# A graph-attention and FFN kernel: four buffers for the spread values, one gelu per block with its fp16 rounding on VectorE, and four twelfths of the second FFN product moved

## The chip, the cores and the metric

The kernel runs on one core of a Trainium2 chip. The metric is the device time of one execution in microseconds. TensorE (PE) multiplies matrices, VectorE (DVE), ScalarE (ACT) and GpSimd (POOL) work elementwise, and SyncE's queue (SP) issues all DMAs of this kernel.

## What is computed

128 graphs of 64 nodes with 384 features go through a masked graph attention and then through a block that mixes sparse attention with a cheap path, and ends in an FFN. Cut to what matters here:

```python
def gnn(x, adj):                       # 12 heads of 32
    q, k, v = split(x @ Wq + bq), split(x @ Wk + bk), split(x @ Wv + bv)
    s = einsum('bhqd,bhkd->bhqk', q, k) / sqrt(32) + beta * adj
    probs = softmax(where(adj > 0, s, -9e15))
    return merge(einsum('bhqk,bhkd->bhqd', probs, v))

def ffn_block(x):
    n = ln(x, g1, b1); scores = sigmoid(n @ Wr + br)
    mask = the 15% of the tokens with the lowest scores (10 of 64)
    attn = attention(n) @ Wo + bo
    mix = (n + scores * pooled) @ Wm + bm
    h = x + where(mask, attn, mix)
    n2 = ln(h, g2, b2)
    return h + gelu(n2 @ W1 + bf1) @ W2 + bf2      # 384 -> 1536 -> 384, exact gelu

x = x + gnn(layernorm(x), adj)
x = x + ffn_block(layernorm(x))
```

## The kernel before

The 8192 tokens go in 16 groups of 512: four tiles of 128 tokens, each with two graphs. Every fp32 matrix is kept as an fp16 high half and an fp16 rest, and a product is three matmuls per 128 rows of the contraction (`product`, line 1282). The kernel is written by hand as one instruction stream per engine with semaphores between them; each engine runs its stream in order. The body of group g (line 1423 for TensorE, `both` for the others) holds the attention of group g, its second block, and the FFN of group g-1, whose pieces are put between the steps of group g so that TensorE has work while the other engines prepare its operands. Group 0 has no FFN to feed in ("not fed"), and after group 15 its FFN runs alone.

**First FFN product.** `feed1` (line 1334) makes one of 12 blocks of 128 hidden features: nine matmuls of 512 columns into PSUM bank 6 or 7, in turn. `fill1` puts two blocks ahead of each of the four `scores(t)` and four behind the last (FILL1, line 264). In `feed_hi` (line 648) ScalarE runs gelu twice on a block, once to fp32 (`gel`, two buffers) and once to fp16 (`hT[0]`, "hT_hi"). `feed_lo` (line 516) on GpSimd subtracts one from the other into `hT[1]` ("hT_lo"). TensorE waits for `f1_hi` before it uses a bank again, and ScalarE waits for `f1_lo` before it uses a `gel` buffer again.

**Second FFN product.** `feed2` (line 1343) is one twelfth of one tile's product: three matmuls of 384 columns. There are 48 such parts in a group, and `fill(n)` puts in the next n of them. How many go to which place is the list FILL (line 265); the places touched by the change are FILL[0] (ahead of the first `turn_probs`), [1] (ahead of `weigh(0)`), [3] (ahead of `weigh(2)`), [4] (ahead of `weigh(3)`), [5] (behind `turn_nh(0)`), [13] (behind the Wo product), [16] (behind the four `scatter`), [18] (behind the matmuls with Z, line 1563).

**Softmax and weighing.** VectorE's `shift(t)` (line 1003) adds the mask, takes the maximum and subtracts it; ScalarE's `expo(t)` takes exp. These stand behind all 12 gelu blocks in ScalarE's stream, so that the table of functions is loaded only twice in a group. `turn_probs(t)` transposes, `turned(t)` on ScalarE (high half) and on VectorE (rest, line 1016) copies to SBUF, and `weigh(t)` (line 1481) multiplies with the values. VectorE's `weighted(t)` (line 1022) divides by the sums, GpSimd adds x (`add_x`), VectorE takes the statistics (`x1_stats`), GpSimd makes the reciprocal root, ScalarE normalises (`normed`), and TensorE turns the result (`turn_nh(t)`).

**Spread values.** `weigh` needs the values v of both graphs of a tile in a block layout (`vB`, line 129) that only a DMA can make: `spread_v(t)` (line 441) is four DMAs from `space_v` into buffer t % 2 of two. SyncE sends tiles 0 and 1 in `start_v` at the end of the group before, as soon as v is ready. It sends tile 2 when `weigh(0)` is over and tile 3 when `weigh(1)` is over (line 460), since they go into the same two buffers.

Of the kernel before, what the change touches and what calls it, by code (L numbers as in the profile page):

```python
# [11 lines left out]
P = 128  # L12
# [35 lines left out]
def gnn_ffn_kernel(nc, x, adj, w, consts, out, groups=GROUPS):  # L48
    ctx = ExitStack()
    with ctx:  # L50
# [75 lines left out]
        qT = space_q  # L126
        k_stage = space_k[:, :].bitcast(F16).rearrange("p (h c n) -> p h c n", h=2, c=KC)
        v_stage = space_v[:, :, :].rearrange("p h (t w) -> p h t w", t=TILES)
        vB = sb("vB", [P, 2, 2, 2, 2 * VROW], F16)
        probs = [space_p[:, i * HEADS * NODES:(i + 1) * HEADS * NODES].rearrange("p (h n) -> p h n", n=NODES)  # L130
                 for i in range(TILES)]
        smax = sb("smax", [P, HEADS])
# [111 lines left out]
        def ctx_head(buf, i):  # L244
# [17 lines left out]
        PART = HC // PARTS  # L262

        FILL1 = [2, 2, 2, 2, 4]
        FILL = [8, 4, 0, 4, 3, 5, 1, 0, 3, 3, 6, 5, 2, 0, 0, 0, 1, 0, 1, 2]
        PARAMS_IN = 16 * 17
        POOL_SETUP = 7
        ROWS_IN = 16 * 5
# [2 lines left out]
        names = """const_in params_in vec_ps setup_dve setup_pool w_in0 w_in1 w_in2 w_in3 w_in4  # L271
            w_hi w_lo w_lo_pool wr_hi wr_lo bias_ps v2_bias_set k2_bias_set q2_bias_set m_bias_set o_bias_set
            f1_bias_set rows_in bm_rows same_set ident_set
            x_in adj_in_ stats1 norm1 y_ready t1_ps yT_hi yT_lo k_ps k_hi k_lo v_ps v_hi v_lo vB_in0 vB_in1
            q_ps q_hi q_lo mask0_set ones_set xbv_set qB_clear p2z_clear adj_used s_ps s_read p_shift p_exp
            pt_ps pt_hi pt_lo pv_ps att_ready
            x1_ready stats2 norm2 hid_ready nh_ready t2_ps nT_hi nT_lo v2_ps v2_hi v2_lo
# [1 line left out]
            gat_hi gat_lo pool_hi pool_lo q2_ps q2_set qB_hi qB_lo pw_ps R_lo_set R_hi s2_ps  # L279
            p2_shift p2_exp p2_set pt2_ps p2T_hi p2T_lo cx_ps ctx_hi ctx_lo o_ps A_set A_hi A_lo  # L280
            mix_ps sc_ps mix_read h_ready stats3 norm3 n2_ready t3_ps n2T_hi n2T_lo resid_set
            f1_ps f1_hi f1_lo f2_ps o_ready out_done0 out_done1 out_done2 out_done3 dve_step pool_step x1b_set""".split()
        s = {n: sem(n) for n in names}

        block = ctx.enter_context(nc.Block())
# [114 lines left out]
        @block.sync  # L400
        def _(sp):
            def load_x(g):
                sp.dma_start(xin[:, :, :], of_group(x_v, g)).then_inc(s["x_in"], 16)
                sp.dma_start(adj_in[:, :, :], of_group(adj_v, g)).then_inc(s["adj_in_"], 16)

            def wide(dst, name, rows):
                sp.dma_start(dst, w[name].rearrange("(a n) -> a n", a=1).to_broadcast([rows, dst.shape[1]]))\
                  .then_inc(s["params_in"], 16)

            def load_w(n):  # L410
                name, row, col, _ = LOADS[n]
                before_ = [m for m in range(n) if STAGE_OF[m] == STAGE_OF[n]]
                if before_:
                    sp.wait_ge(*is_split(before_[-1]))
                    if FFN_V <= before_[-1] < FFN_2:
                        sp.wait_ge(s["bias_ps"], biases_done(before_[-1]))
                sp.dma_start(staged(n), w[name][row:row + D, col:col + D].rearrange("(c p) n -> p c n", p=P))\
                  .then_inc(s[f"w_in{STAGE_OF[n]}"], 16)

            load_x(0)  # L420
            sp.dma_start(const[:, :], consts).then_inc(s["const_in"], 16)
            load_w(GNN_V)
            load_w(GNN_K)
            load_w(GNN_Q)
            for n, name in enumerate(VECTORS):
                rows = w[name].rearrange("(c p) -> c p", p=P)
                sp.dma_start(vec_rows[KC * n:KC * n + rows.shape[0], :], rows).then_inc(s["params_in"], 16)
            for dst, name, rows in ((bv_bc, "L0_gnn_bv", P), (bf2_bc, "L0_ffn_bf2", P), (bo_bc, "L0_ffn_bo", SELN),
                                    (bm_bc, "L0_ffn_bm", 96), (beta_bc, "L0_gnn_beta", P), (br_bc, "L0_ffn_br", P)):
                wide(dst[:, :], name, rows)  # L430
            for n in range(FFN_V, FFN_1):
                load_w(n)

            def load_rows():

                sp.wait_ge(s["bm_rows"], 3)
                sp.wait_ge(s["m_bias_set"], 2)
                for i, row in enumerate((RA[0:1, :], A_lo[0:1, :], RA[32:33, :], A_lo[32:33, :], RA[32:33, :])):
                    sp.dma_start(RA[YM + i:YM + i + 1, :], row).then_inc(s["rows_in"], 16)

            def spread_v(t):

                for b in range(2):
                    for e in range(2):
                        sp.dma_start(vB[64 * e:64 * e + 64, t % 2, :, b, e * VROW:(e + 1) * VROW],  # L445
                                     v_stage[64 * b:64 * b + 64, :, t, e * VROW:(e + 1) * VROW])\
                          .then_inc(s[f"vB_in{t % 2}"], 16)

            def start_v(g):
                sp.wait_ge(s["v_lo"], count(g, TILES, TILES))  # L450
                sp.wait_ge(s["ones_set"], count(g, 2, 2))
                spread_v(0)
                spread_v(1)

            def both(g, feed, more):
                first = isinstance(g, int) and g == 0
                if first:
                    load_w(FFN_1)
                    load_w(FFN_1 + 1)
                for t in range(2, TILES):  # L460
                    sp.wait_ge(s["pv_ps"], count(g, TILES, t - 1))
                    spread_v(t)
                if more:

                    sp.wait_ge(s["x1_ready"], count(g, TILES, TILES))
                    load_x(g + 1)
                if first:
                    load_w(FFN_1 + 2)
                    load_w(FFN_1 + 3)
                    load_rows()  # L470
                    for n in range(FFN_2, len(LOADS)):
                        load_w(n)
                if feed:
                    send(g - 1)
                if more:
                    start_v(g + 1)

            def send(f):
                for t in range(TILES):
                    sp.wait_ge(s["o_ready"], count(f, TILES, t + 1))  # L480
                    sp.dma_start(of_group(out_v, f)[:, t, :], resid[:, t, :]).then_inc(s[f"out_done{t}"], 16)

            def first_steps():
                sp.wait_ge(s["setup_pool"], POOL_SETUP)
                start_v(0)

            for_groups(sp, first_steps, both)
            send(groups - 1)
            for t in range(TILES):
                sp.wait_ge(s[f"out_done{t}"], 16 * groups)  # L490
# [136 lines left out]
        def _(act):  # L627
# [20 lines left out]
            def feed_hi(f, m):  # L648

                act.wait_ge(s["f1_ps"], count(f, HC, m + 1))  # L650
                if m >= 2:
                    act.wait_ge(s["f1_lo"], count(f, HC, m - 1))
                act.activation(gel[m % 2], bank(6 + m % 2), ACT.Gelu, bias=bf1[:, m:m + 1])  # L653
                act.activation(hT[0][:, m, :], bank(6 + m % 2), ACT.Gelu, bias=bf1[:, m:m + 1])\  # L654
                   .then_inc(s["f1_hi"], 1)

            def make_y(g):
                for t in range(TILES):
# [183 lines left out]
        def _(dve):  # L842
# [5 lines left out]
            dve.tensor_tensor(ones[:, :], ones[:, :], ident, ALU.add).then_inc(s["setup_dve"], 1)  # L848
            for folded, wide_ in ((ident2, ident), (before2, before), (after2, after)):
                dve.tensor_tensor(folded[:, :], wide_[:, 0:NODES], wide_[:, NODES:P], ALU.add).then_inc(s["same_set"], 1)  # L850

            def prepare_vectors():
                dve.wait_ge(s["vec_ps"], 1)
# [124 lines left out]
            def both(g, feed, more):  # L978
# [68 lines left out]
                def sum_of(t):  # L1047
                    if feed:
                        summed(f, t)

                shift(0)
                shift(1)
                if first:
                    bias_sums(FFN_V)
                shift(2)
                shift(3)
                if first:
                    bias_sums(FFN_M)
                turned(0)
                turned(1)  # L1060
                weighted(0)
# [211 lines left out]
                steps.end()  # L1273

            for_groups(dve, first_steps, both)
            for t in range(TILES):
                summed(groups - 1, t)

# [2 lines left out]
        def _(pe):  # L1281
# [52 lines left out]
            def feed1(f, m):  # L1334
                if m == 0:

                    pe.wait_ge(s["n2T_lo"], count(f, TILES, TILES))
                if m >= 2:
                    pe.wait_ge(s["f1_hi"], count(f, HC, m - 1))
                product(bank(6 + m % 2), lambda c, h: w_1[h][:, c, m * P:(m + 1) * P],  # L1340
                        lambda c, h: n2T[h][:, c], range(KC)).then_inc(s["f1_ps"], 1)

            def feed2(f, t, part):

                if part == 0:
                    if t < 2:
                        pe.wait_ge(s["f1_hi"], count(f, HC, HC - 1 + t))
                    else:
                        pe.wait_ge(s["o_ready"], count(f, TILES, t - 1))
                if t == 0:  # L1350
# [72 lines left out]
            def body(g, feed, more):  # L1423
# [57 lines left out]
                def weigh(t):  # L1481

                    pe.wait_ge(s["pt_lo"], count(g, TILES, t + 1))
                    if t >= 2:
                        pe.wait_ge(s["att_ready"], count(g, TILES, t - 1))
                    pe.wait_ge(s[f"vB_in{t % 2}"], count(g, 128, 64 * (t // 2 + 1)))
                    for a in range(PAIRS):
                        for n, (i, j) in enumerate(((0, 0), (0, 1), (1, 0))):
                            for b in range(2):
                                o = psum[b * NODES:(b + 1) * NODES, PV_BANK[t], a * 2 * VW:(a + 1) * 2 * VW]  # L1490
                                col = slice((b * PAIRS + a) * NODES, (b * PAIRS + a + 1) * NODES)
                                rhs = vB[:, t % 2, j, b, :].rearrange("p (e k) -> p e k", e=2)[:, :, a * VW:(a + 1) * VW]
                                last = pe.matmul(o, pT[t % 2][i][:, col], rhs, start=(n == 0), stop=(n == 2))  # L1493
                    last.then_inc(s["pv_ps"], 1)

# [238 lines left out]
```

## Time and profile before

| | |
|---|---|
| median of 3 runs | 1815.67 us (1811.9 to 1816.84) |
| profiled execution | 1808.79 us, of which the span of the trace is 1807.0 us |
| busy share of the span | PE 96%, DVE 61%, ACT 51%, POOL 40% |
| mean granted clock of TensorE | 0.987 of full speed |
| chain that ended last | PE 90%, SP queue 4%, DVE 2%, DMA 2%, issue 1% |

The middle groups repeat with a period of some 108 us and look alike; the rows below are mostly from group 6, which is the stretch from about 680 to 787 us. Times in a timeline are from the start of the span. A start in a timeline of TensorE is that of the first matmul of a row; matmuls overlap, so a row's duration is longer than the distance to the next one. An idle time in square brackets stands ahead of the instruction of its row, with what ended it.

### The profile page before, as it was taken

What the parts mean: (1) busy time and instruction counts of PE and PEld (TensorE: products, weight loads), DVE (VectorE), ACT (ScalarE), POOL (GpSimd) and SP (SyncE); (2) the same over time, 40 slices, a digit from 0 to 9 for tenths busy, and PEclk for the clock granted to TensorE, in tenths of its full rate; (3) what the DMA queues carried; (4) which work ended last, traced back from release to release, by engine and by line L of the source; (5) the groups of instructions that cost most, each with busy time, mean ns of one, the idle gap of its engine ahead of it and who ended that gap; (6) DMA issues with size and microseconds to landing.
All of it is one profiled execution on the core that took longest, in us unless ns stands there. A gap on an engine that the chain in (4) does not pass through costs nothing.

```text
span 1807.0 us, 47408 instructions
## 1 busy us (share of the span) xinstructions
PE 1741.4 (96%) x18873; PEld 1014.4 (56%) x18873; DVE 1110.9 (61%) x3191; ACT 926.7 (51%) x1681; POOL 727.7 (40%) x992
## 2 busy tenths in 40 slices
PE   6789999999999999999999999999999999999989
PEld 3554655656455565655656465565655656465554
DVE  6775765747656574765747566574765757476550
ACT  4546455454554546455454555546455454545532
POOL 3234444444343433434444433443434343433422
PEclk9879999999999999999999999999999999999989
DMA  5310101001010100101001010100101000010000
GB/s 167 84 40 11 40 20 35 24 12 35 16 40 20 36 14 12 40 21 35 24 11 35 16 40 20 35 17 13 36 21 40 20 22 24 16 40 19 15 14 18
DMA packets 70797, 54.05 MB, mean 30 GB/s; under 512 B 47418, under 2 KB 70548, under 8 KB 70548
## 3 DMA queue, kind: packets, MB, share of 16 engines
q1 hardware_dynamic: 70548, 50.60, 9.9%
q8 instruction: 172, 2.82, 0.7%
q14 instruction: 77, 0.63, 0.1%
HBM read 25.01 MB, written 12.58 MB: 21 GB/s over the span
## 4 chain that ended last, share of the span: by engine, by line
PE 90%; SPq 4%; DVE 2%; DMA 2%; issue 1%; ACT 0%; POOL 0%; DVEq 0%; ACTq 0%
PE psum L1289 51%; PE psum L1355 18%; PE psum L1603 5%; SPq L445 4%; PE psum L1466 2%; DMA vB<-space_v 2%; PE psum L1592 2%; PE psum L1371 2%; PE psum L1493 1%; PE psum L1297 1%; PE psum L1645 1%; PE psum L1477 1%; PE psum L1618 1%; PE psum L1326 1%; PE psum L1564 1%; PE psum L1636 1%
## 5 line engine op out<-in xcount | busy, mean ns | idle before, releaser
L519 POOL TENSOR_TENSOR hT_lo<-space_g,hT_hi 128x512 f16<-128x512 f32 x192 | 221.8, 1155 | 355.0 <-ACT hT_hi L654 355.0
L1289 PE MATMUL psum<-space_n,w_hi 128*128 128x512 f16 x1152 | 344.6, 381 | 1.8 <-DVE space_n L945 1.6
L1355 PE MATMUL psum<-w_hi,hT_hi 128*128 128x384 f16 x768 | 251.0, 327 | 0.0
L1355 PE MATMUL psum<-w_hi,hT_lo 128*128 128x384 f16 x768 | 250.3, 326 | 0.6 <-issue 0.3
L1355 PE MATMUL psum<-w_lo,hT_hi 128*128 128x384 f16 x768 | 250.3, 326 | 0.0
L511 POOL TENSOR_TENSOR rstd<-ve,minus_half 128x1 f32<-128x1 f32 (+1 forms) x192 | 116.3, 606 | 324.7 <-DVE neg_mean L927 322.4
L653 ACT ACTIVATE space_g<-psum,vecs 128x512 f32<-128x512 f32 x192 | 131.9, 687 | 170.6 <-PE psum L1289 170.4
L1289 PE MATMUL psum<-space_n,w_lo 128*128 128x512 f16 x576 | 218.9, 380 | 0.0
L1289 PEld LDWEIGHTS psum<-space_n,w_hi 128*128 128x128 f16 x1152 | 107.7, 98 | 127.3 <-issue 3.3
L1018 DVE TENSOR_TENSOR space_u<-psum,space_u 128x768 f16<-128x768 f32 x64 | 59.5, 950 | 152.5 <-ACT space_u L719 152.4
L1009 DVE TENSOR_TENSOR space_p<-psum,mask 128x768 f32<-128x768 f32 x64 | 61.3, 958 | 127.5 <-PE psum L1466 127.5
L573 POOL TENSOR_TENSOR x<-x,xin 128x384 f32<-128x384 f32 x64 | 63.9, 999 | 174.4 <-DVE x L1029 174.4
L1289 PE MATMUL psum<-w_v_hi,space_t_hi 128*128 128x384 f16 (+1 forms) x384 | 128.0, 333 | 2.6 <-DVE space_t_lo L945 2.1
L654 ACT ACTIVATE hT_hi<-psum,vecs 128x512 f16<-128x512 f32 x192 | 130.4, 679 | 0.0
L1289 PE MATMUL psum<-w_v_lo,space_t_hi 128*128 128x384 f16 (+1 forms) x384 | 127.0, 331 | 0.0
L1289 PE MATMUL psum<-w_v_hi,space_t_lo 128*128 128x384 f16 (+1 forms) x384 | 126.9, 331 | 0.0
L1289 PE MATMUL psum<-space_t_hi,w_qk_hi 128*128 128x512 f16 x288 | 109.3, 380 | 0.0
L1289 PE MATMUL psum<-space_t_lo,w_qk_hi 128*128 128x512 f16 x288 | 109.2, 379 | 0.0
L1289 PE MATMUL psum<-space_t_hi,w_qk_lo 128*128 128x512 f16 x288 | 109.2, 379 | 0.0
L1355 PEld LDWEIGHTS psum<-w_hi,hT_hi 128*128 128x128 f16 x768 | 75.0, 98 | 58.0 <-issue 11.7
L1355 PEld LDWEIGHTS psum<-w_hi,hT_lo 128*128 128x128 f16 x768 | 75.1, 98 | 49.8
L1355 PEld LDWEIGHTS psum<-w_lo,hT_hi 128*128 128x128 f16 x768 | 75.2, 98 | 45.0
(257 smaller groups left out, 3987.9 us busy)
## 6 DMA issues: line engine op xcount, KB each, us to landing
vB<-space_v SPq DMA_DIRECT2D x256, 49.5 KB, 2.0
xin<-x_dram SPq DMA_DIRECT2D x16, 768.0 KB, 4.9
out_dram<-resid SPq DMA_DIRECT2D x64, 192.0 KB, 1.9
hT_hi<-L_ffn_W_dram SPq DMA_DIRECT2D x4, 576.0 KB, 4.0
adj_in<-adj_dram SPq DMA_DIRECT2D x16, 128.0 KB, 4.7
hT_lo<-L_ffn_W_dram SPq DMA_DIRECT2D x3, 576.0 KB, 3.9
hT_hi<-L_gnn_Wv_dram SPq DMA_DIRECT2D x1, 576.0 KB, 5.9
hT_hi<-L_gnn_Wk_dram SPq DMA_DIRECT2D x1, 576.0 KB, 7.0
```

Of the source, the lines that this page charges most:

```text
L445: sp.dma_start(vB[64 * e:64 * e + 64, t % 2, :, b, e * VROW:(e + 1) * VROW], v_stage[64 * b:64 * b + 64, :, t, e * VROW:(e + 1) * VROW])\
L511: steps.done(pl.tensor_tensor(rstd[:, t, :], ve[:, t, :], minus_half[:, 0:n], ALU.pow))
L519: pl.tensor_tensor(hT[1][:, m, :], gel[m % 2][:, :], hT[0][:, m, :], ALU.subtract)\
L573: pl.tensor_tensor(x1[:, t, :], att[:, t, :], xin[:, t, :], ALU.add).then_inc(s["x1_ready"], 1)
L653: act.activation(gel[m % 2], bank(6 + m % 2), ACT.Gelu, bias=bf1[:, m:m + 1])
L654: act.activation(hT[0][:, m, :], bank(6 + m % 2), ACT.Gelu, bias=bf1[:, m:m + 1])\
L1009: dve.tensor_tensor(by_bank, sc, allowed, ALU.add).then_inc(s["s_read"], 1)
L1018: dve.tensor_tensor(pT[t % 2][1].rearrange("p (b n) -> p b n", b=2), banks(PT_BANK[t], 2)[:, :, 0:D], pT[t % 2][0].rearrange("p (b n) -> p ...
L1289: last = pe.matmul(o, lhs(k, a), rhs(k, b), start=(n == 0), stop=(n == total_ - 1))
L1355: last = pe.matmul(bank(6 + t % 2, width=D), hT[a][:, m, t * P:(t + 1) * P], w_2[b][:, m, :], start=(n == 0), stop=(n == 3 * HC - 1))
L1371: last = pe.transpose(psum[:, o[b], col:col + NODES], src[own, t + n, c * P:(c + 1) * P], ident[own, own])
L1603: last = pe.matmul(bank(MIX_BANK[t], width=D), nT[a][:, c, tok], w_m[b][:, c, :], start=(n == 0), stop=(n == 3 * KC - 1))
```

## The change

`vB` gets four buffers instead of two, each with a semaphore of its own, and all 16 spreading DMAs of a group go out in `start_v`; the two waits for `pv_ps` in SyncE's stream are gone. ScalarE runs gelu once per block, to fp32. A new `feed_round` on VectorE copies the fp32 buffer to fp16 (`hT[0]`) and signals `f1_hi`, which GpSimd still waits for. TensorE waits for the new `f1_gel` of ScalarE instead of `f1_hi`. VectorE's copies stand two ahead of each `shift(t)`, and four between `shift(3)` and `turned(0)`. Of the 48 parts, FILL[0], [1], [3] and [4] lose one each, and [5], [13], [16] and [18] get one each.

```diff
-        vB = sb("vB", [P, 2, 2, 2, 2 * VROW], F16)
+        vB = sb("vB", [P, TILES, 2, 2, 2 * VROW], F16)
...
-        FILL = [8, 4, 0, 4, 3, 5, 1, 0, 3, 3, 6, 5, 2, 0, 0, 0, 1, 0, 1, 2]
+        FILL = [7, 3, 0, 3, 2, 6, 1, 0, 3, 3, 6, 5, 2, 1, 0, 0, 2, 0, 2, 2]
...
-                        sp.dma_start(vB[64 * e:64 * e + 64, t % 2, :, b, e * VROW:(e + 1) * VROW],
+                        sp.dma_start(vB[64 * e:64 * e + 64, t, :, b, e * VROW:(e + 1) * VROW],
                                      v_stage[64 * b:64 * b + 64, :, t, e * VROW:(e + 1) * VROW])\
-                          .then_inc(s[f"vB_in{t % 2}"], 16)
+                          .then_inc(s[f"vB_in{t}"], 16)
...
             def start_v(g):
                 sp.wait_ge(s["v_lo"], count(g, TILES, TILES))
                 sp.wait_ge(s["ones_set"], count(g, 2, 2))
-                spread_v(0)
-                spread_v(1)
+                for t in range(TILES):
+                    spread_v(t)
...
-                for t in range(2, TILES):
-                    sp.wait_ge(s["pv_ps"], count(g, TILES, t - 1))
-                    spread_v(t)
...
-                act.activation(gel[m % 2], bank(6 + m % 2), ACT.Gelu, bias=bf1[:, m:m + 1])
-                act.activation(hT[0][:, m, :], bank(6 + m % 2), ACT.Gelu, bias=bf1[:, m:m + 1])\
-                   .then_inc(s["f1_hi"], 1)
+                act.activation(gel[m % 2], bank(6 + m % 2), ACT.Gelu, bias=bf1[:, m:m + 1])\
+                   .then_inc(s["f1_gel"], 1)
...
+            def feed_round(f, m):
+                dve.wait_ge(s["f1_gel"], count(f, HC, m + 1))
+                dve.tensor_copy(hT[0][:, m, :], gel[m % 2]).then_inc(s["f1_hi"], 1)
...
+                rounded(0, 1)
                 shift(0)
+                rounded(2, 3)
                 shift(1)
                 if first:
                     bias_sums(FFN_V)
+                rounded(4, 5)
                 shift(2)
+                rounded(6, 7)
                 shift(3)
                 if first:
                     bias_sums(FFN_M)
+                rounded(8, 9, 10, 11)
                 turned(0)
...
+            for m in range(HC):
+                feed_round(groups - 1, m)
             for t in range(TILES):
                 summed(groups - 1, t)
...
-                    pe.wait_ge(s["f1_hi"], count(f, HC, m - 1))
+                    pe.wait_ge(s["f1_gel"], count(f, HC, m - 1))
...
-                        pe.wait_ge(s["f1_hi"], count(f, HC, HC - 1 + t))
+                        pe.wait_ge(s["f1_gel"], count(f, HC, HC - 1 + t))
...
-                    pe.wait_ge(s[f"vB_in{t % 2}"], count(g, 128, 64 * (t // 2 + 1)))
+                    pe.wait_ge(s[f"vB_in{t}"], count(g, 64, 64))
```

## Rows read from the trace of the kernel before

**Rows 1.** The page's table of engines: busy time, share of the span, instructions.
```profile
PE 1741.4 (96%) x18873; PEld 1014.4 (56%) x18873; DVE 1110.9 (61%) x3191; ACT 926.7 (51%) x1681; POOL 727.7 (40%) x992
```

**Rows 2.** Waits of TensorE over the span: total us, times, longest.
```profile
PE psum L1493 <- DMA vB<-space_v: 21.6, 25, 1.8
```

**Rows 3.** Chain of waits, group 6: start, us, what.
```profile
714.78 3.90 PE psum L1355 x24
...
722.49 0.59 SPq L445
...
727.12 2.63 DMA vB<-space_v
```

**Rows 4.** Timeline of TensorE, group 6: start, us, line, out<-in, count.
```profile
718.35 0.33 PE L1355 MATMUL psum<-w_hi,hT_lo 128*128 128x384 f16 x1
718.61 1.09 PE L1477 MATMUL psum<-const,space_p 64*128 64x64 f32 x24
...
726.14 0.33 PE L1355 MATMUL psum<-w_hi,hT_lo 128*128 128x384 f16 x1
726.53 0.76 PE L1493 MATMUL psum<-vB,space_u 128*64 128x66 f16 x36
...
728.54 0.33 PE L1355 MATMUL psum<-w_hi,hT_lo 128*128 128x384 f16 x1
729.88 0.76 PE L1493 MATMUL psum<-vB,space_u 128*64 128x66 f16 x36 [1.02 <-DMA vB<-space_v]
...
733.40 0.49 PE L1297 MATMUL psum<-const,space_n 128*128 128x128 f32 x3
```

**Rows 5.** Timeline of TensorE, group 0, which is not fed.
```profile
63.56 0.76 PE L1493 MATMUL psum<-vB,space_u 128*64 128x66 f16 x36 [1.34 <-DMA vB<-space_v]
66.15 1.21 PE L1493 MATMUL psum<-vB,space_u 128*64 128x66 f16 x36 [1.82 <-DMA vB<-space_v]
```

**Rows 6.** Timeline of ScalarE, group 6: last gelu, table, first two exps, first normed tile.
```profile
714.82 0.69 ACT L653 ACTIVATE space_g<-psum,vecs 128x512 f32<-128x512 f32 x1 [0.68 <-PE psum L1289]
...
716.10 1.28 ACT L715 ACT_TABLE_LOAD   x1
717.39 1.58 ACT L715 ACTIVATE space_p<-space_p 128x768 f32<-128x768 f32 x2
...
727.57 0.71 ACT L725 ACTIVATE space_n<-x,nmr,rstd 128x384 f32<-128x384 f32 x1 [2.55 <-POOL nmr L513]
```

**Rows 7.** Timeline of VectorE, group 6: the last shift, and turned(3).
```profile
706.97 0.96 DVE L1009 TENSOR_TENSOR space_p<-psum,mask 128x768 f32<-128x768 f32 x1 [1.75 <-PE psum L1466]
...
726.40 0.95 DVE L1018 TENSOR_TENSOR space_u<-psum,space_u 128x768 f16<-128x768 f32 x1
```

**Rows 8.** The page's costliest groups: the subtraction and the second gelu.
```profile
L519 POOL TENSOR_TENSOR hT_lo<-space_g,hT_hi 128x512 f16<-128x512 f32 x192 | 221.8, 1155 | 355.0 <-ACT hT_hi L654 355.0
...
L654 ACT ACTIVATE hT_hi<-psum,vecs 128x512 f16<-128x512 f32 x192 | 130.4, 679 | 0.0
```

**Rows 9.** VectorE, single lines: ns min/median/max, first and last start, shapes.
```profile
L1158 DVE CAST Y<-Z x1: 195/195/195, 755.5 to 755.5; 128x80 f16<-128x80 f32 x1
...
L859 DVE COPY space_g<-vecs x1: 546/546/546, 20.9 to 20.9; 128x384 f32<-128x384 f32 x1
...
L909 DVE TENSOR_TENSOR w_lo<-hT_lo,w_hi x3: 549/551/551, 141.0 to 141.9; 128x384 f16<-128x384 f32 x3
L909 DVE TENSOR_TENSOR w_lo<-hT_hi,w_hi x3: 1261/1262/1268, 142.4 to 144.7; 128x384 f16<-128x384 f32 x3
```

**Rows 10.** Timeline of GpSimd, group 0, in the stretch of the last of those rows.
```profile
141.94 3.65 POOL L531 TENSOR_TENSOR w_lo<-hT_hi,w_hi 128x384 f16<-128x384 f32 x3 [1.80 <-ACT w_hi L641]
```

**Rows 11.** Timeline of SyncE's queue, end of group 6: the eight DMAs of tiles 0 and 1.
```profile
786.09 5.16 SPq L445 DMA_DIRECT2D vB<-space_v  x8
```

**Rows 12.** Timeline of TensorE, last group, behind its FILL[16].
```profile
1749.79 0.90 PE L1371 MATMUL psum<-const,space_n 64*128 64x64 f32 x12 [3.48 <-ACT space_n L823]
```

**Rows 13.** Groups by line and shape: GpSimd's one memset of vB.
```profile
L558 POOL MEMSET vB<- 128x3168 f16 x1 | 3.0, 3006 | 0.0
```

More of the change, by code:

```diff
@@ L273, in gnn_ffn_kernel @@
             f1_bias_set rows_in bm_rows same_set ident_set
-            x_in adj_in_ stats1 norm1 y_ready t1_ps yT_hi yT_lo k_ps k_hi k_lo v_ps v_hi v_lo vB_in0 vB_in1
+            x_in adj_in_ stats1 norm1 y_ready t1_ps yT_hi yT_lo k_ps k_hi k_lo v_ps v_hi v_lo vB_in0 vB_in1 vB_in2 vB_in3
             q_ps q_hi q_lo mask0_set ones_set xbv_set qB_clear p2z_clear adj_used s_ps s_read p_shift p_exp
@@ L281, in gnn_ffn_kernel @@
             mix_ps sc_ps mix_read h_ready stats3 norm3 n2_ready t3_ps n2T_hi n2T_lo resid_set
-            f1_ps f1_hi f1_lo f2_ps o_ready out_done0 out_done1 out_done2 out_done3 dve_step pool_step x1b_set""".split()
+            f1_ps f1_gel f1_hi f1_lo f2_ps o_ready out_done0 out_done1 out_done2 out_done3 dve_step pool_step x1b_set""".split()
         s = {n: sem(n) for n in names}
@@ L1049, in sum_of, with rounded @@
                         summed(f, t)
+                def rounded(*blocks):
+                    if feed:
+                        for m in blocks:
+                            feed_round(f, m)
+                rounded(0, 1)
                 shift(0)
+                rounded(2, 3)
                 shift(1)
@@ L1491, in weigh @@
                                 col = slice((b * PAIRS + a) * NODES, (b * PAIRS + a + 1) * NODES)
-                                rhs = vB[:, t % 2, j, b, :].rearrange("p (e k) -> p e k", e=2)[:, :, a * VW:(a + 1) * VW]
+                                rhs = vB[:, t, j, b, :].rearrange("p (e k) -> p e k", e=2)[:, :, a * VW:(a + 1) * VW]
                                 last = pe.matmul(o, pT[t % 2][i][:, col], rhs, start=(n == 0), stop=(n == 2))
```

## The prediction, made before the changed kernel was run

> **What bounds the kernel now.** I read the table of engines first: TensorE is busy for 96% of the span [rows 1], so a change pays where it shortens TensorE's own stream or one of its waits, and this change leaves all of TensorE's matmuls in. Then the waits of TensorE: the largest is at line 1493, `weigh`, for the DMAs that spread v, 21.6 us in 25 waits [rows 2]. Then the chain of waits in a middle group: behind `weigh(1)` it leaves TensorE, runs through SyncE's eight issues from 722.49 and a transfer that lands from 727.12 to 729.75 [rows 3], and comes back at `weigh(3)`. The reader is to see that the wait is made by program order: SyncE may send tiles 2 and 3 only when `weigh(0)` and `weigh(1)` have freed the two buffers. The middle groups show no other idle time of TensorE worth a row.
>
> **Four buffers.** Undisturbed, the next step starts 0.26 after the start of the last matmul of a part (718.35 to 718.61). `weigh(2)` starts 0.39 behind it and `weigh(3)` 1.34 [rows 4], so group 6 loses 0.13 + 1.08 = 1.21 us, where the rows' idle time shows 1.02: each wait costs about 0.06 more than its idle time. Over the span: 21.6 less group 0's 1.34 and 1.82 [rows 5] is 18.4 in 23 waits, and 23 x 0.06 = 1.4 on top gives 19.8 us in the 15 fed groups, 1.32 each. All of that can go, for v is there in time: SyncE takes 5.16 us for eight DMAs from 786.09 [rows 11], so sixteen take 10.3, and with the 2.6 of the landing [rows 3] tile 3 is there at about 799. The next group's `weigh(3)` comes some 108 us behind 729.88, at 838. Nothing but a load of x that is due tens of us later stands behind those DMAs on SyncE. GpSimd clears vB once, at the start, in 3.0 us [rows 13]; that becomes 6.0, and GpSimd's result is first asked for at `add_x(0)` of group 0, around 60 us. I cost it at nothing.
>
> **What is late next.** A part takes 3.90 / 8 = 0.49 us [rows 3]. `weigh(3)` loses four parts ahead of it, so TensorE asks for it at 728.54 + 0.26 - 0.13 - 4 x 0.49 = 726.71. What it needs besides v is VectorE's `turned(3)`, which starts at 726.40 and takes 0.95 [rows 7]. VectorE is busy without a gap from the division behind `weigh(1)` on, and `weigh(1)` comes two parts earlier, so this ends at 727.35 - 0.98 = 726.37: 0.3 to spare. Then `turn_nh(0)`, at 726.71 + 0.70 = 727.41, needs the normed tile 0: 727.57 + 0.71 = 728.28 [rows 6], also on that chain, so 727.30. That is 0.1 to spare, about the length of a handoff, so I take 0.05 lost per group. The sixth part at FILL[5] then covers the chain of tile 1. Gain per fed group: 1.32 - 0.05 = 1.27, and 15 x 1.27 = 19.0 us.
>
> **One gelu instead of two.** 192 times 679 ns [rows 8], 130 us of ScalarE, 8.1 per group, on an engine that is busy half the time. It is worth something in one place. The last gelu to fp32 starts at 714.82, the fp16 one ends at 716.10, then come a table load of 1.28 and two exps of 0.79 [rows 6], so exp(0) ends at 718.18 and exp(1) at 718.97. FILL[0] has one part less, so TensorE asks for them at 718.61 - 0.49 = 718.12 and, a transposed tile later, at 718.64 [rows 4]. With two gelus both would come late, by 0.1 and 0.3. With one, the load starts at about 715.5 and exp(1) ends at 718.4. So this pays for the part taken from FILL[0] and adds nothing of its own.
>
> **The copy on VectorE.** No row has a dense 128x512 copy from fp32 to fp16. The nearest below is the cast of 80 columns, 195 ns; the nearest above is the copy of 384 columns from a broadcast source, 546 ns, which scales to 0.73; the subtraction of 384 columns takes 1.26 where GpSimd runs its own subtractions, against 0.55 where it doesn't [rows 9, 10]. I take 0.4, by the dense cast, and keep 0.2 to 1.26. VectorE idles 1.75 us ahead of each shift [rows 7] and gets two copies there, so copies of up to 0.87 don't make it fall behind. The odd copy must wait for its gelu and so pushes the shift back by 0.5; the shifts' results are asked for 4 us later by the next `scores` and, for the last, by an exp at 716.8, where VectorE was done by 709.9. The four copies behind `shift(3)` stand ahead of `turned(0)`; the last one follows the gelu that ends at 715.5 and is done by 716, and `turned(0)` has nothing to read before 719.5. GpSimd's subtraction moves from behind ScalarE to behind VectorE, and its last one ends at about 717.4; its half is asked for by the twelfth part, behind the transposed tiles. TensorE no longer waits for `f1_hi` but for the first gelu, 0.68 earlier. All of it is hidden: 0.
>
> A stretched copy is the rule that speaks against this change. The rows show it: three subtractions of VectorE and three of GpSimd that read SBUF take 3.65 us together and stretch each of VectorE's from 0.55 to 1.26 [rows 9, 10]. The Trainium skill, "SBUF — State Buffer", section "SBUF: two separate sides", says that GpSimd and VectorE share a pair of ports as an exclusive lock, and that a copy in a two-port mode takes it too, where the other engine fully blocks. By that rule the copies meet GpSimd's subtraction here. A copy held up by the whole of it would take 0.4 + 1.155 [rows 8]; only the odd copy of a pair can meet one, and the pair then still fits into 1.75 us, so the sum stays. If both stretch it is rival A.
>
> **The moved parts.** Four are taken where the stall was and four are put where TensorE has no idle time, so in the middle groups their time, 1.95 us, only moves. In the last group no next group is fed in, and the part added at FILL[16] lies in front of a wait of 3.48 us [rows 12], so its 0.49 is hidden once. The others (`scatter`, rows set) get more cover and gain at most 0.05.
>
> **Group 0** waits 3.2 us for v [rows 5], but has no parts for cover, and the same chain of VectorE follows at once: I give it 0.5, between 0 and 1.5.
>
> **The sum.** 19.0 + 0.5 + 0.5 = 20.0 us off the profiled execution: 1808.79 - 20.0 = 1788.8. The median of the runs lies 0.38% above that execution, so by the same ratio 1788.8 x 1815.67 / 1808.79 = **1795.6 us**.
>
> **Rivals.** *A: the copies turn slow, and the kernel too.* Every copy takes the 1.26 us of the stretched subtraction. Then VectorE falls behind by 2 x 1.26 - 1.75 = 0.77 per tile, and `shift(3)` ends at 709.9 + 1.26 + 3 x 0.77 = 713.5. The copy of block 8 (1.26), GpSimd's subtraction (1.16) and then gelu of block 10 (0.69), with 0.15 for handoffs, end at 716.8; only then is bank 6 free, and the second product would have begun at 714.7. That is 2.1 per group, 31 in 15 groups, less the 20 gained: 1827. Each 0.1 us of copy counts eight times in that sum, so the wait appears from a copy of 1.0 and eats the gain from 1.17. For it: the stretched rows. Against it: GpSimd is busy with it for 2 x 1.155 of each 4.69 us, and the next subtraction can't start before the copy is done. 5%.
> *B: the chain behind `weigh(1)` takes over.* My spare times are 0.3 and 0.1 us, all shifts are by rows of one group, and four parts are gone in front. If handoffs or a held copy cost 0.5 more in each fed group, the gain is 20.0 - 7.5 = 12.5: about 1803. 20%.
> *C: the stall only moves.* The waits of TensorE for v turn into waits for `turned(3)`, for the exps and for `turn_nh` almost whole, as each of these moves with TensorE only in part, and 1.0 to 1.3 per group come back: a gain of 0 to 5, about 1813. Against it: the shifts worked out above. 8%.
> *D: more than the sum*: the 19.8 whole, 1.5 in group 0, 0.5 and 0.8 from cover: 22.6 and 1793; it lies in the forecast's own spread.
>
> **How the numbers follow.** Forecast 67% with D inside it, B 20%, C 8%, A 5%. The range holds the forecast and B: its upper end, 1808, is a gain of 7.6, between B and C; its lower end, 1789, is D's 1793 less the 4 us by which the lowest run before lies under the median. A measurement of this kernel can tell about 0.3% from no change, which is 5.4 us: faster means below 1810.2. The forecast, B and a little of C are there: 0.88. Most of C is within it, 0.07; A gives 0.05.
>
> **What would show it.** In the changed trace: no wait of TensorE for vB, a period of the middle groups 1.3 us shorter, the dense copy at about 0.4 us, no idle of TensorE over 0.1 ahead of `weigh(3)` and `turn_nh(0)`, no wait for the exps, and the first part behind the twelfth block without a gap. A copy above 1.0, a gap there, or idle time at line 1297 behind `weigh(3)` would prove me wrong.

## The result and the profile after

The changed kernel took 1782.32 us (median of 4 runs, 1782.09 to 1784.83), the kernel before 1814.05 on the same chip (4 runs, 1811.9 to 1816.84): ratio 0.9827, interval 0.9809 to 0.9846. In a second measurement on another chip they took 1783.76 and 1811.45, ratio 0.9846 (0.9832 to 0.986). The forecast was 1795.6 with a lower end of 1789: the direction was right, the time lies 13.3 us below it and under the range.

The page of the kernel after, its length, its table of engines and its chain by engine:

```profile
span 1780.3 us, 47520 instructions
...
PE 1731.7 (97%) x18873; PEld 1015.2 (57%) x18873; DVE 1180.8 (66%) x3383; ACT 818.6 (46%) x1489; POOL 729.1 (41%) x992
...
PE 92%; DVE 3%; POOL 2%; issue 1%; ACT 1%; DMA 0%; POOLq 0%; SPq 0%; DVEq 0%; ACTq 0%
```

Against [rows 1], ScalarE lost the second gelu and VectorE took on 83 us of copies. The span fell from 1807.0 to 1780.3, by 26.7. The groups by line and shape show the roundings and what stands beside them:

```profile
L516 POOL TENSOR_TENSOR hT_lo<-space_g,hT_hi 128x512 f16<-128x512 f32 x192 | 221.9, 1156 | 358.4 <-DVE hT_hi L851 358.4
L650 ACT ACTIVATE space_g<-psum,vecs 128x512 f32<-128x512 f32 x192 | 131.9, 687 | 274.2 <-PE psum L1302 273.9
L851 DVE CAST hT_hi<-space_g 128x512 f16<-128x512 f32 x192 | 83.0, 432 | 172.5 <-ACT space_g L650 172.5
```

The copy takes 432 ns, 0.4 as taken, and GpSimd's subtraction 1156 where it took 1155 [rows 8]. Among TensorE's waits none for vB is left. Of those that answer to [rows 2], these two belong to the change (total us, times, longest):

```profile
PE psum L1310 <- ACT space_n L721: 5.0, 15, 1.5
...
PE psum L1506 <- DVE space_u L1019: 2.4, 2, 1.3
```

The second is group 0, where `weigh` now waits for VectorE in place of v. The first is the wait for the normed tile at `turn_nh`, one short piece per group. The timeline of TensorE in group 5, the last `weigh` and the turn behind it, shows one. In the kernel before the same turn has none (group 6, behind the last `weigh` of [rows 4]); before, then after:

```profile
730.58 0.55 PE L1297 MATMUL psum<-const,space_n 128*128 128x128 f32 x3
```

```profile
609.71 0.76 PE L1506 MATMUL psum<-vB,space_u 128*64 128x66 f16 x36
610.68 0.52 PE L1310 MATMUL psum<-const,space_n 128*128 128x128 f32 x3 [0.21 <-ACT space_n L721]
```

**Where the 26.7 us came from.** I cut each trace at the first `scores` of group 0, of group 1 and of the last group, and read the busy time of each stretch. Before (columns: stretch, its length, then each engine's busy time with its instructions, the granted clock, the DMA share and rate):

```profile
38.30:152.60 114.30, 95.64 (x1085) 65.01 (x1091) 85.74 (x236) 56.58 (x112) 38.10 (x56) 0.84 0.21 58
152.60:1662.20 1509.60, 1490.88 (x16403) 862.72 (x16407) 943.74 (x2730) 790.75 (x1428) 626.84 (x855) 1.00 0.09 25
1662.20:1807.00 144.80, 132.72 (x1288) 75.72 (x1287) 57.71 (x164) 60.88 (x106) 49.07 (x56) 0.96 0.05 15
```

After:

```profile
37.30:150.90 113.60, 95.35 (x1077) 64.08 (x1077) 86.81 (x237) 55.97 (x111) 38.08 (x56) 0.83 0.22 59
150.90:1636.50 1485.60, 1482.20 (x16402) 864.86 (x16402) 1004.43 (x2898) 696.35 (x1260) 626.31 (x855) 1.00 0.10 26
1636.50:1780.30 143.80, 132.82 (x1288) 75.64 (x1287) 66.77 (x187) 47.78 (x83) 48.94 (x56) 0.96 0.04 12
```

Group 0 gave 0.7 us (0.6 by the starts to a hundredth, 114.26 and 113.65), the fourteen groups in the middle 24.0, the last group with its tail 1.0, and the part ahead of the first `scores` 1.0 (37.3 for 38.3; the repeated run of the changed kernel has 38.3, so this one is spread and no gain). The middle row holds the lesson of this case. The reader is to compare the first pair of numbers: TensorE's idle time there fell from 1509.60 - 1490.88 = 18.7 us to 3.4, which is 15.3. The stretch shrank by 24.0. The other 8.7 us came out of *busy* time, with the same 16,400 matmuls at the same clock. A matmul's row is longer than its turn in the stream, as two of them in the timeline show, 0.33 us long and 0.16 apart:

```profile
598.21 0.33 PE L1368 MATMUL psum<-w_hi,hT_lo 128*128 128x384 f16 x1
598.37 0.33 PE L1368 MATMUL psum<-w_hi,hT_hi 128*128 128x384 f16 x1
```

So a stall of up to some 0.2 us (0.33 - 0.16 = 0.17 in these rows) ends inside the row ahead of it, shows no idle time, and is counted as work.

So I took the ledger from *starts* alone: the mean distance between the starts of two steps of TensorE, over groups 1 to 14. The period went from 107.83 to 106.11 us, and one part is 0.49.

| step, per group | before | after | after, less the parts moved | gain |
|---|---|---|---|---|
| turned probs 0 to `weigh(0)` | 3.08 | 2.55 | 3.04 | 0.04 |
| turned probs 2 to `weigh(2)` | 3.24 | 2.10 | 2.59 | 0.65 |
| `weigh(2)` to `weigh(3)` | 3.14 | 1.78 | 2.27 | 0.87 |
| `weigh(3)` to `turn_nh(0)` | 0.70 | 0.96 | 0.96 | -0.26 |
| `turn_nh(0)` to `turn_nh(1)` | 2.82 | 3.28 | 2.79 | 0.03 |
| Z to the turned rows (FILL[18]) and on to `s2` | 7.20 | 7.46 | 6.97 | 0.23 |
| `scatter` to the turned n2 (FILL[16]) | 10.09 | 10.33 | 9.84 | 0.25 |
| the rest | | | | -0.09 |
| sum | | | | 1.72 |

### The profile page after: what moved, and what is told of

It is laid out like the page before. It is cut to its first block, busy times and chain, and to the rows that moved or that the text cites. A ratio compares the mean times of both kernels' runs of the same rounds, so it can differ in the third digit from the quotient of the medians.

```text
span 1780.3 us, 47520 instructions
## 1 busy us (share of the span) xinstructions
PE 1731.7 (97%) x18873; PEld 1015.2 (57%) x18873; DVE 1180.8 (66%) x3383; ACT 818.6 (46%) x1489; POOL 729.1 (41%) x992
## 3 DMA queue, kind: packets, MB, share of 16 engines
q8 instruction: 172, 2.82, 0.7%
## 4 chain that ended last, share of the span: by engine, by line
PE 92%; DVE 3%; POOL 2%; issue 1%; ACT 1%; DMA 0%; POOLq 0%; SPq 0%; DVEq 0%; ACTq 0%
PE psum L1302 52%; PE psum L1368 19%; PE psum L1616 5%; PE psum L1479 3%; PE psum L1605 2%; PE psum L1384 2%; PE psum L1506 2%; PE psum L1490 1%; PE psum L1310 1%; PE psum L1658 1%; PE psum L1631 1%; POOL x L570 1%; PE psum L1577 1%; PE psum L1649 1%; PE psum L1339 1%
## 5 line engine op out<-in xcount | busy, mean ns | idle before, releaser
L516 POOL TENSOR_TENSOR hT_lo<-space_g,hT_hi 128x512 f16<-128x512 f32 x192 | 221.9, 1156 | 358.4 <-DVE hT_hi L851 358.4
L851 DVE CAST hT_hi<-space_g 128x512 f16<-128x512 f32 x192 | 83.0, 432 | 172.5 <-ACT space_g L650 172.5
L1302 PEld LDWEIGHTS psum<-space_n,w_lo 128*128 128x128 f16 x576 | 56.6, 98 | 68.7 <-issue 1.1
```

The lines of the kernel that those rows point to most:

```text
L516: pl.tensor_tensor(hT[1][:, m, :], gel[m % 2][:, :], hT[0][:, m, :], ALU.subtract)\
L851: dve.tensor_copy(hT[0][:, m, :], gel[m % 2]).then_inc(s["f1_hi"], 1)
L1302: last = pe.matmul(o, lhs(k, a), rhs(k, b), start=(n == 0), stop=(n == total_ - 1))
```

## The experiments

Periods below are this mean over groups 1 to 14. The kernels were measured in three sets, each on one chip with the kernel before beside them, whose medians were 1811.31, 1810.45 and 1811.45 us.

**The kernel before, once more.** Does its stall vary between executions? No edit.

> The kernel before, unchanged, profiled once more. Theory V: SyncE's issues and the landings vary from execution to execution, and with two buffers that variation enters TensorE's stream, so the times of this kernel lie between 1808 and 1817 and a slower execution shows more wait of TensorE for vB (26 us in an execution of 1814), with everything else alike. Rival: the spread of the times has another cause, and the wait for vB stays at 21.6 us whatever the time.

1810.97 us, ratio 0.9996 (0.9987 to 1.0006). Its waits of TensorE begin with

```profile
PE psum L1493 <- DMA vB<-space_v: 25.3, 29, 1.8
```

where [rows 2] have 21.6 in 25: the same kernel, with 3.7 us more in this wait and a span 2.4 us longer (1809.4). The wait does vary between executions, and of the two the one that I forecast from had the smaller one. But it isn't all of the difference. The period is 107.91, so the fourteen middle groups account for 1.2 us of the 2.4. Another 0.9 stands in the first FFN product behind the last group, 25.99 us for 25.05, at a granted clock of 0.90 for 0.93.

**The buffers alone.** The kernel before, with

```diff
-        vB = sb("vB", [P, 2, 2, 2, 2 * VROW], F16)
+        vB = sb("vB", [P, TILES, 2, 2, 2 * VROW], F16)
...
-                spread_v(0)
-                spread_v(1)
+                for t in range(TILES):
+                    spread_v(t)
```

> The four buffers alone, with two gelus and the old FILL. Theory T1: the buffers give back the stall (1.32 us a group and no wait at turn_nh(0), 20 us in all), and the rest of the measured gain comes from the moved parts, so this is 1785 to 1787, some 4 us above the changed kernel. Rival T2: the whole gain is the buffers', because the DMAs in the middle of the stream cost TensorE more than its idle time showed: then it is 1780 to 1782. Rival T3: the gelu gives a large part: then it is above 1792.

1789.28 us, ratio 0.9876 (0.986 to 0.9893), period 106.43. That is above all of T1's 1785 to 1787; the period alone, 0.32 per group above the changed kernel, gives the 4 to 5 us that T1 expected, and the last section has what came on top. No wait for vB is left; the distances to `weigh(2)` and `weigh(3)` fell by 0.58 and 0.88, 1.46 together. That is the price of the stall, where the prediction had 1.32 and the idle time alone 18.4 / 15 = 1.23. Four buffers by themselves are 81% of the gain in the period (1.40 of 1.72).

**Two buffers in the changed kernel.**

```diff
-        vB = sb("vB", [P, TILES, 2, 2, 2 * VROW], F16)
+        vB = sb("vB", [P, 2, 2, 2, 2 * VROW], F16)
```

with SyncE's waits of the kernel before.

> The changed kernel with two buffers again: gelu once and the new FILL stay. Theory T1: the chain of SyncE hangs on weigh(0) and weigh(1), which come 1.0 us earlier, but TensorE asks for weigh(3) 2 us earlier still, so the stall grows from 1.4 to some 3.9 us a group: a period of 108.6 us, 1818 to 1824, slower than the kernel before. Rival: the stall is the same 1.4 and the moved parts and the gelu keep their gains: 1803 to 1806.

1821.48 us, ratio 1.0071 (1.0052 to 1.0091), period 108.49. Its waits of TensorE begin with

```profile
PE psum L1509 <- DMA vB<-space_v: 40.6, 31, 2.9
```

The time and the period came as T1 had them, the stall didn't: `weigh(2)` and `weigh(3)` together come 2.69 us later than without it, not 3.9, where the kernel before loses 1.46 in the same way. That fits parts taken from in front which had been cover for that chain; the other two parts of the change without the buffers are worse than neither.

**The old FILL in the changed kernel.**

```diff
-        FILL = [7, 3, 0, 3, 2, 6, 1, 0, 3, 3, 6, 5, 2, 1, 0, 0, 2, 0, 2, 2]
+        FILL = [8, 4, 0, 4, 3, 5, 1, 0, 3, 3, 6, 5, 2, 0, 0, 0, 1, 0, 1, 2]
```

> The changed kernel with the old FILL list. T1: two stalls of 0.23 (behind the matmuls with Z) and 0.26 (between the first two value products) that the new list covers come back, and the wait of 0.28 at turn_nh(0) goes: 0.2 a group, 3 us slower than the changed kernel, 1785. Rival: the moved parts only move their time, as predicted, and the time is 1778 to 1782.

1785.14 us, ratio 0.9853 (0.9837 to 0.9869), period 106.23. Against the buffers alone the one gelu is worth 0.20 per group here (the stretches ahead of `weigh(0)` and `weigh(2)` are 0.13 and 0.08 shorter), and moving the parts another 0.12. T1 had 0.2 for the latter: its time of 1785 came, its size per group didn't.

**Two gelus in the changed kernel.**

```diff
-                act.activation(gel[m % 2], bank(6 + m % 2), ACT.Gelu, bias=bf1[:, m:m + 1])\
-                   .then_inc(s["f1_gel"], 1)
+                act.activation(gel[m % 2], bank(6 + m % 2), ACT.Gelu, bias=bf1[:, m:m + 1])
+                act.activation(hT[0][:, m, :], bank(6 + m % 2), ACT.Gelu, bias=bf1[:, m:m + 1])\
+                   .then_inc(s["f1_hi"], 1)
```

> The changed kernel with gelu twice on ScalarE again and no copy on VectorE. The prediction's step: the exps come late by 0.1 and 0.3 for the transposes, because FILL[0] has one part less: 0.3 a group, 1786 to 1788, with TensorE's second transposed tile waiting for exp. Rival: the chain of TensorE is not touched by the gelu and the time is 1782; or it is worth over 0.6 a group, 1791 or more.

1792.96 us, ratio 0.9898 (0.9882 to 0.9915), period 106.67, 0.56 above the changed kernel. That is nearly double the 0.3 of the prediction's step, and the time lies in the rival's range of 1791 or more, though 0.56 is under its 0.6 (the last section has the rest). One of its waits of TensorE, and ScalarE's timeline at the end of a group's gelus:

```profile
PE psum L1489 <- ACT space_p L712: 3.0, 16, 0.2
```

```profile
602.81 0.69 ACT L650 ACTIVATE space_g<-psum,vecs 128x512 f32<-128x512 f32 x1 [0.68 <-PE psum L1301]
603.40 0.68 ACT L651 ACTIVATE hT_hi<-psum,vecs 128x512 f16<-128x512 f32 x1
604.10 1.28 ACT L712 ACT_TABLE_LOAD   x1
605.39 1.58 ACT L712 ACTIVATE space_p<-space_p 128x768 f32<-128x768 f32 x2
```

The second gelu stands between the first and the table load, and the turned probabilities wait for the exps, as forecast for this shape. The idle time is 3.0 / 16 = 0.2 per group; by starts it is 0.26 at each of the first two turns, 0.53 together.

**One part from FILL[18] back to FILL[8]**, and **one from FILL[16] back to FILL[10]**, each alone in the changed kernel:

```diff
-        FILL = [7, 3, 0, 3, 2, 6, 1, 0, 3, 3, 6, 5, 2, 1, 0, 0, 2, 0, 2, 2]
+        FILL = [7, 3, 0, 3, 2, 6, 1, 0, 4, 3, 6, 5, 2, 1, 0, 0, 2, 0, 1, 2]
```

```diff
-        FILL = [7, 3, 0, 3, 2, 6, 1, 0, 3, 3, 6, 5, 2, 1, 0, 0, 2, 0, 2, 2]
+        FILL = [7, 3, 0, 3, 2, 6, 1, 0, 3, 3, 7, 5, 2, 1, 0, 0, 1, 0, 2, 2]
```

> The changed kernel with the part of FILL[18] moved on to FILL[8]. T1: the wait for the rows, hidden under the modelled end of the matmuls, comes back: 0.17 to 0.23 a group, 3 us in the span, all of it between the matmuls with Z and the Q product. Rival, my prediction: at most 0.05 a group, under 1 us.

> The changed kernel with the part of FILL[16] moved to FILL[10]. T1: the wait between the first two value products comes back, 0.25 a group, and the last group loses the 0.49 that was hidden there: 4 us. Rival, my prediction: 0 in the middle groups and 0.5 in the last.

1786.27 us (0.987, 0.9853 to 0.9884; period 106.32) and 1788.63 (0.9881, 0.9864 to 0.9897; period 106.39): 0.21 and 0.28 per group lost, about as T1 had them, though neither place shows idle time before or after. In the second, the stretch of the last group from its first `scores` to `scatter` took the 0.49 more that T1 and the prediction had (80.82 for 80.34 us). The chain of waits shows what the parts cover. Before, from Z to the turned rows, and behind `scatter`:

```profile
748.32 0.78 PE psum L1564 x8
749.10 0.59 PE psum L1355 x3
749.70 0.01 issue
749.70 0.55 PE psum L1571 x3
...
776.43 0.49 PE psum L1355 x3
776.92 1.46 PE psum L1289 x9
778.39 6.57 PE psum L1289 x36
```

After:

```profile
522.89 0.78 PE psum L1577 x8
523.67 1.08 PE psum L1368 x6
524.75 0.33 PE psum L1584 x3
...
551.76 0.98 PE psum L1368 x6
552.74 7.79 PE psum L1302 x45
```

One part of three matmuls came in at each place and costs 0.49. But 0.59 + 0.01 + 0.55 = 1.15 became 1.08 + 0.33 = 1.41, and 0.49 + 8.03 = 8.52 became 0.98 + 7.79 = 8.77: about 0.25 more each. The other half filled a stall that had no idle time of its own: the three turns had taken 0.55 for 0.33, and the 45 matmuls behind `scatter` 1.46 + 6.57 = 8.03 for 7.79.

**One part from FILL[5] to FILL[4]**, in the changed kernel:

```diff
-        FILL = [7, 3, 0, 3, 2, 6, 1, 0, 3, 3, 6, 5, 2, 1, 0, 0, 2, 0, 2, 2]
+        FILL = [7, 3, 0, 3, 3, 5, 1, 0, 3, 3, 6, 5, 2, 1, 0, 0, 2, 0, 2, 2]
```

> The changed kernel with the part of FILL[5] moved back to FILL[4], ahead of weigh(3). T1: turn_nh(0) then finds its normed tile ready, the wait of 0.26 a group goes, and tile 1 is still in time: 3.5 to 4 us faster than the changed kernel, 1778.5. Rival: the chain of VectorE and GpSimd hangs on weigh(3) too and the wait moves to the next turn_nh: no change, 1782.

1778.36 us, ratio 0.9825 (0.9809 to 0.9842), period 105.84. To compare it with the changed kernel on one chip, both were measured again side by side:

> The changed kernel as it is, on the chip and in the call of the next kernel, to compare the two. Theory V (the spread between executions and chips is 0.2 to 0.3%): ratio to the kernel before 0.980 to 0.986, time 1779 to 1786 us, span 1778 to 1783. Rival (the 1782.3 of the first measurement was a lucky chip and the forecast's 1795.6 is nearer): ratio 0.989 or more.

> The changed kernel with the sixth part at FILL[5] given to FILL[4]. Theory T1 (the sixth part at FILL[5] hid nothing that the fourth one at FILL[4] doesn't hide better, as the normed tile 0 is late at turn_nh(0) by 0.26 us per group): 3 to 5 us below the changed kernel of the same call, ratio to it 0.997 to 0.998. Rival (the difference of 4 us between two calls was the chip, for both stood 1.75% below their kernel before): within 1.5 us of the changed kernel of the same call.

The changed kernel 1783.76 us (5 runs, 1783.37 to 1785.21), the variant 1779.64 (5 runs, 1777.38 to 1780.89): 4.1 us less, without overlap, and 0.9821 (0.9807 to 0.9835) of the kernel before. The chip isn't the cause. In the timeline the last `weigh` and the turn behind it now follow without a gap:

```profile
609.42 0.76 PE L1506 MATMUL psum<-vB,space_u 128*64 128x66 f16 x36
610.12 0.55 PE L1310 MATMUL psum<-const,space_n 128*128 128x128 f32 x3
```

0.70 apart, for 0.97 in the changed kernel: all of that wait is covered, and the five parts left at FILL[5] cover the next tile as before. This version beats both kernels.

**A slower rounding**, in the changed kernel:

```diff
+                dve.tensor_tensor(hT[1][:, m, :], gel[m % 2], gel[m % 2], ALU.add)
                 dve.tensor_copy(hT[0][:, m, :], gel[m % 2]).then_inc(s["f1_hi"], 1)
```

> The changed kernel with an addition of 128x512 on VectorE ahead of each rounding copy, written to a half that GpSimd overwrites, so each rounding takes about 0.36 + 0.72 = 1.1 us of VectorE. Theory T1 (two roundings per tile have 2 x 0.36 + 1.07 = 1.79 us; 1.1 each makes VectorE late by 0.4 per tile, 1.8 at the copy of block 8, and gelu of block 10 by about 1.3, of which 1.0 is slack ahead of the second product): 0.3 to 0.6 us per fed group, 1786 to 1795 us. Rival A as the prediction priced it (a wait from a copy of 1.0 on, eight times the excess): 1.2 per group, 18 us, about 1800. Rival C (the copies are hidden at any length, because VectorE idles 172 us ahead of them): no change, 1779 to 1785.

1833.86 us, ratio 1.0121 (1.0105 to 1.0138), period 109.47: every expectation was far too low. The timelines of VectorE and GpSimd in group 5 tell why:

```profile
595.68 0.42 DVE L852 CAST hT_hi<-space_g 128x512 f16<-128x512 f32 x1
596.02 0.68 DVE L851 TENSOR_TENSOR hT_lo<-space_g 128x512 f16<-128x512 f32 x1
596.62 1.38 DVE L852 CAST hT_hi<-space_g 128x512 f16<-128x512 f32 x1
597.92 0.94 DVE L1011 TENSOR_TENSOR space_p<-psum,mask 128x768 f32<-128x768 f32 x1
...
615.56 1.25 DVE L851 TENSOR_TENSOR hT_lo<-space_g 128x512 f16<-128x512 f32 x1 [0.53 <-ACT space_g L650]
```

```profile
596.18 1.53 POOL L516 TENSOR_TENSOR hT_lo<-space_g,hT_hi 128x512 f16<-128x512 f32 x1 [2.63 <-DVE hT_hi L852]
598.08 1.16 POOL L516 TENSOR_TENSOR hT_lo<-space_g,hT_hi 128x512 f16<-128x512 f32 x1 [0.36 <-DVE hT_hi L852]
...
615.11 1.15 POOL L516 TENSOR_TENSOR hT_lo<-space_g,hT_hi 128x512 f16<-128x512 f32 x1 [0.36 <-DVE hT_hi L852]
```

The subtraction issued at 596.18, behind an addition that had begun at 596.02, takes 1.53 for 1.16. It ends at 597.71. The copy issued at 596.62 ends at 598.00, 0.29 behind it, and takes 1.38 for 0.42: it stood still until GpSimd was through. At 615.56 it is the addition that comes second, and takes 1.25 for 0.68 while GpSimd's 1.15 stays whole. So whichever of the two instructions comes second ends only behind the first, as if it had waited for the whole of it. Each tile now takes 5.68 us of VectorE (597.92 to its next start at 603.60) where TensorE brings one every 4.69. Without the 0.96 of the held copy it would be 4.72, an estimate from these rows, so the lateness is nearly all the exchange's. With 0.99 per tile for four tiles the gelus wait for a free buffer:

```profile
ACT space_g L650 <- POOL hT_lo L516: 197.4, 96, 3.5
```

**Slower still.** As the one before, and

```diff
+                dve.tensor_reduce(spare[:, m:m + 1], gel[m % 2], AX_X, ALU.max)
```

> As the one before, with a maximum over 128x512 on VectorE beside the addition, so each rounding takes about 1.75 us. Theory T1: VectorE is late by 1.6 per tile, 6.4 us at the copy of block 8, TensorE waits about 5 us per fed group for the gelus of blocks 10 and 11 and the exps: 1855 to 1880 us. Rival A as priced: 8 x (1.75 - 1.0) = 6.0 per group, 90 us, 1872. Rival C: under 1800.

1893.16 us, ratio 1.045 (1.0432 to 1.0469), period 113.13: again above every expectation. Its waits of TensorE are for the late shifts and for the late gelus:

```profile
PE psum L1482 <- DVE space_p L1013: 38.2, 31, 1.5
PE psum L1371 <- ACT space_g L651: 31.5, 15, 2.2
PE psum L1305 <- ACT space_g L651: 18.2, 17, 1.1
```

A maximum that runs beside a subtraction keeps its time, in the timelines of VectorE and GpSimd:

```profile
614.01 0.68 DVE L853 TENSOR_REDUCE spare<-space_g 128x1 f32<-128x512 f32 x1
614.61 0.79 DVE L854 CAST hT_hi<-space_g 128x512 f16<-128x512 f32 x1
```

```profile
613.58 1.54 POOL L517 TENSOR_TENSOR hT_lo<-space_g,hT_hi 128x512 f16<-128x512 f32 x1 [3.22 <-DVE hT_hi L854]
```

0.68 for the maximum, inside the subtraction that ends at 615.12; the copy behind it is again held, until 615.40.

## Why the prediction was right and where it failed

**Right:** what bounds the kernel, and that the four buffers take all of TensorE's wait for v away with nothing new on SyncE; that the copy takes 0.4 and is hidden; that the exps would be late with two gelus and aren't with one; that `turn_nh(0)` takes some of the gain back. The buffers alone, two buffers in the new kernel and two gelus in it each bear one of these out, and the part moved from FILL[5] to FILL[4] the last.

**The size was wrong, by 13.3 us.** In the traces' own time the forecast gain was 20.0, the measured one 26.7: 6.7 us. Another 6.8 came from the last step of the sum, the scaling from the profiled execution to the median; the measured median lies 0.2 above its own profile. Of the 6.7, the first four points below give 7.2, 2.1, -3.2 and 1.6 us over the 15 fed groups, and the rest of the ledger takes 1.4 back.

- *"The others get more cover and gain at most 0.05"* is the step that failed in kind, and the sum took nothing for it. Cover at FILL[18] and FILL[16] is worth 0.23 and 0.25 per group by starts, 0.21 and 0.28 by undoing each: 7 us in all. I read "no idle time" as "no stall".
- *"Each wait costs about 0.06 more than its idle time"*: 0.15 by the buffers alone, (15 x 1.46 - 18.4) / 23, so 1.46 per group and not 1.32, and 1.57 in the repeated run of the kernel before. The gap was read off the two waits of one group.
- *"So I take 0.05 lost per group"* at `turn_nh(0)`: 0.26. The margin of 0.1 was the difference of two chains of a dozen terms. The forecast asked to look for idle time over 0.1 there, and 0.21 is there.
- *One gelu "adds nothing of its own"*: about 0.1 per group with the new FILL (0.04 ahead of `weigh(0)`, 0.07 ahead of `weigh(2)`), 0.20 with the old one. With two gelus the exps are late by 0.26 and by another 0.26, 0.53 in all, where I had 0.1 and then 0.3 in all.
- *The last group*, 1.27 + 0.49 forecast, gave 1.84 up to `scatter` (80.34 us for 82.18), and the part added at FILL[16] was hidden as forecast. The first FFN product behind it gave 0.81 of that back: 25.86 us for 25.05, at a granted clock of 0.90 for 0.93. In the repeated run it took 26.28 at 0.89, and the kernel before has it too in its repeated run (25.99 at 0.90). So this part varies between executions of either kernel.
- *Group 0*: 0.5 forecast, 0.6 measured.
- *"The pair then still fits into 1.75 us"*, with one copy held by a whole subtraction: by the figures there it is 0.4 + 0.4 + 1.155 = 1.96 and doesn't. Nothing came of it, as the longest copy took 0.54.
- *"The median of the runs lies 0.38% above that execution"*: true of three runs. Over 7 to 13 runs each, the kernel before has medians of 1810.5 to 1811.5, and the profiled execution, at 1808.79, lies below every one of those runs. Scaling took the gap between one short execution and three longer ones for a property of the kernel. In part it may be the stall for v, which the changed kernel no longer has; in part it is the granted clock, which it still has (the last section). How much is which stays open.

**Rival A** didn't come: the copy takes 0.43, not 1.26. The slow roundings bear out its chain, from a late VectorE to the gelus and to TensorE, but not its cause, that every copy stretches, nor its price. It let a wait appear from a copy of 1.0, at 0.8 per 0.1. The slow rounding costs 0.60 + 0.34 = 0.94 us of VectorE undisturbed, below that threshold, and still lost 3.36 per group. What decided was less the rounding's own length than whether the copy's issue fell into GpSimd's subtraction, for then it takes 1.38. By the rule that the prediction cites from the Trainium skill, "SBUF — State Buffer", section "SBUF: two separate sides", whoever starts first has the shared ports for its whole instruction, and the other blocks. The traces of the slow roundings agree, with 1.38 for 0.42, 1.25 for 0.68 and 1.53 for 1.16. In the changed kernel the two do meet, by a hair. In group 5 the odd copy of a tile starts while a subtraction still runs, in the timelines of VectorE and GpSimd:

```profile
588.74 0.42 DVE L851 CAST hT_hi<-space_g 128x512 f16<-128x512 f32 x1
590.22 0.45 DVE L851 CAST hT_hi<-space_g 128x512 f16<-128x512 f32 x1 [1.07 <-ACT space_g L650]
```

```profile
589.24 1.16 POOL L516 TENSOR_TENSOR hT_lo<-space_g,hT_hi 128x512 f16<-128x512 f32 x1 [2.03 <-DVE hT_hi L851]
```

It issues 0.18 us before the subtraction ends at 590.40, ends 0.27 behind that, and pays 0.03. In the whole trace 61 of the 192 copies meet a subtraction, at most 0.26 before its end, and take 0.43 to 0.54. VectorE idles 1.07 us ahead of the copy shown, so by VectorE's own time a delay of that size would fit too; no run tests it. **B** came in part: the chain behind `weigh(1)` costs 0.21 more than forecast where B had 0.5, and one twelfth moved from FILL[5] to FILL[4] hides even that. **C** didn't come. **D**, more than the sum, came, by more than its 1793.

## What to carry to other kernels

Price a stall from the starts of the steps around it, as a mean over all groups, against the same steps with the wait undone; where matmuls overlap their rows, neither "busy" nor "no idle time" excludes a stall of 0.2 us. Filler goes where a wait is hidden in this way, and one part at a time tells which place needs it. Before an operation goes from ScalarE to VectorE beside GpSimd, ask when it is issued, not only how long it takes: a copy that meets GpSimd's instruction ends only behind it.

## What the runs showed of the hardware that I had not expected

The exchange of whole instructions between VectorE and GpSimd is regular: in the changed kernel and the two with slow roundings 220 copies meet a subtraction, and each ends 0.28 to 0.29 us behind it, whether it was held for 0.03 or for 0.96. The maximum over 128x512 in SBUF isn't held at all: 0.67 to 0.68 us in each of the 81 cases that fall into a subtraction, as in the others.

TensorE's clock in group 0 differs between executions. In the stretch from 60 to 70 us its granted clock is 0.67 before and in the changed kernel; in the trace of the kernel with the buffers alone it is at its lower level throughout, 0.50, the column before the last two here:

```profile
60.00:70.00 10.00, 6.90 (x138) 5.62 (x135) 8.37 (x26) 6.71 (x12) 5.69 (x8) 0.50 0.01 2
```

Group 0 then takes 116.5 us for 113.65. The traces with the old FILL, with two gelus, with two buffers and with the slowest rounding have it too (116.0 to 117.3), 2.3 to 3.7 us of their spans and no part of what they were made to test. It isn't fixed by the kernel, as far as the mean granted clock of whole executions tells. The kernel with the old FILL had 0.983 in its traced execution, with a span of 1785.0 us, and 0.987 in the three others, with spans of 1783.1 to 1783.5. The changed kernel had 0.987 in three executions, with spans of 1780.3 to 1780.6, and 0.984 in the fourth, with 1783.0. The buffers alone and the two gelus had 0.983 to 0.985 in three of four, and their medians lie some 2 us above what their periods give. That fits the clock, but which stretch ran slow is seen only in a traced execution. What decides it wasn't tried.
